# Attention: gates of the first unit applied in its exponentials, the policy's sums on ScalarE, and another order of the first loads

### What does this kernel compute?

```python
Q = (x @ wq.T + bq)...;  K = (x @ wk.T + bk)...;  V = (x @ wv.T + bv)...   # heads of 32
scores = einsum('bhqd,bhkd->bhqk', Q, K) / sqrt(32)       # then the causal mask, -1e9
xm = x.mean(axis=1)
policy_w = softmax(gelu(xm @ sw1.T + sb1) @ sw2.T + sb2)
hid = gelu(einsum('bd,pcd->bpc', xm, pw1) + pb1)
gates = softmax(einsum('bpc,phc->bph', hid, pw2) + pb2)
head_gates = einsum('bp,bph->bh', policy_w, gates)
attn = softmax(scores * head_gates[:, :, None, None])
out = einsum('bhqk,bhkd->bhqd', attn, V)...;  return out @ wo.T + bo
```

### Which lines change?

In unit 0 q is taken out with the constant scale and its own bias, without gates; the gates of its four heads go into a tile of their own (`gate0`) and scale unit 0's exponentials. The row sums of x for the policy come from ScalarE's accumulating output: for entry 0 from the activation that makes the high part anyway, for the other entries from a pass of its own, where VectorE had a reduction. SyncE now loads wk, x, wq, constants, masks, wv, w1; the bias of q and k is loaded on ScalarE's queue. In the plan the q products of unit 0 stand beside its k products.

```diff
-                and (n == "k" or has(("pol", 1 if b else 0, 10))))
+                and (n == "k" or u == 0 or has(("pol", 1 if b else 0, 10))))
...
-            put("ACT", work, 0.08 + 0.00083 * n, out, lambda: room(pf), lambda: pf.take(key))
+            put("ACT", work, (0.08 if u else 0.17) + 0.00083 * n, out, lambda: room(pf) and (u > 0 or has(("pol", 0, 9))),
+                lambda: pf.take(key))
...
-                                     lambda: after(3.4, lambda: put("DVE", ("sumx", b, k), 1.13, summed)),
+                                     lambda: after(3.4, lambda: put("ACT", ("sumx", b, k), 1.05, summed)),
...
-        for item, at in ([(("loadw", "wk"), 6.3)] + [(("loadx0", k), 8.0 + k) for k in range(4)]
-                         + [(("loadw1",), 15.5), (("loadw", "wv"), 17.0), (("loadw", "wq"), 20.0), (("consts",), 21.0), (("masks",), 23.0)]):
+        for item, at in ([(("loadw", "wk"), 6.3)] + [(("loadx0", k), 8.0 + 1.1 * k) for k in range(4)]
+                         + [(("loadw", "wq"), 14.5), (("consts",), 16.0), (("masks",), 18.0), (("loadw", "wv"), 19.0), (("loadw1",), 23.0)]):
...
+        flow.order["ACT"].append(("bqk",))
+        after(7.0, lambda: put("DVE", ("qbias",), 0.1))
...
-            first = {(0, "k"): -2.0, (1, "k"): -1.8, (0, "q"): -1.8}.get((u, n), u - 2) + QSPAN * i / 4
+            first = {(0, "k"): -3.0, (0, "q"): -3.0, (1, "k"): -1.8}.get((u, n), u - 2) + QSPAN * i / 4
...
-    WST = {"wk": 0, "wv": 1, "wq": 0, "wo": 1}
+    WST = {"wk": 0, "wq": 1, "wv": 0, "wo": 1}
...
+                    act.activation(xh[:, k, :], x0st[k], ACT.Copy, scale=XS, accum_out=xm[:, 0, k:k + 1]).then_inc(x_hi, 1)
+            elif kind == "sumx":
...
+                act.activation(stageb[i][:, :], stageb[i][:, :], ACT.Copy, scale=XS, accum_out=xm[:, b, k:k + 1]).then_inc(xm_act, 1)
...
-                dve.tensor_reduce(xm[:, b, k:k + 1], x, AXX, ALU.add).then_inc(xm_dve, 1)
...
-                if n == "q":
+                if n == "q" and u == 0:
+                    scale, bias = US * HD ** -0.5, qb0[:, 0:1]
+                    w.wait_ge(init_dve, 1)
+                elif n == "q":
                     scale, bias = qsc[:, b, g:g + 1], qbi[:, b, g:g + 1]
                     w.wait_ge(pol_dve, 24 if b == 0 else 48)
...
+                if u == 0:
+                    w.wait_ge(gate0_dve, 1)
+                    act.activation(Pf[pf.at[key]][:, off:512], pb[:, off:512], ACT.Exp, scale=gate0[:, j:j + 1]).then_inc(p_exp, 1)
+                else:
+                    act.activation(Pf[pf.at[key]][:, off:512], pb[:, off:512], ACT.Exp).then_inc(p_exp, 1)
...
+                    if r == 0:
+                        dve.tensor_copy(gate0[:, :], bank_of(it)[:, 128:132]).then_inc(gate0_dve, 1)
```

More of the change, by code:

```diff
@@ L540, in lo @@
                 done.add(("w1", name[1]) if name[0] == "w1" else ("splitw", name[0]))
-                if name[0] == "wv":
-                    put("SP", ("loadw", "wo"), 0.5, lambda: after(5.5, lambda: landed(("loadw", "wo"))))
+                if name[0] == "wq":
+                    put("SP", ("loadw", "wo"), 0.5, lambda: after(6.5, lambda: landed(("loadw", "wo"))))
             put("ACT", ("splitw", *name), 1.75, lambda: put("DVE", ("splitw", *name), 2.2, lo))
@@ L557, in lo @@
                         done.add(("splitx", 0))
-                        for i in range(4):
-                            put("DVE", ("sumx", 0, i), 1.13, lambda i=i: i == 3 and policy(0))
-                put("ACT", ("splitx", 0, k), 0.95, lambda: put("DVE", ("splitx", 0, k), 1.15, lo))
+                        policy(0)
+                put("ACT", ("splitx", 0, k), 1.05, lambda: put("DVE", ("splitx", 0, k), 1.15, lo))
             elif item[0] == "masks":
@@ L681, in attention_phase @@
     hgd = sb("hgd", [4, 4, 16], F32)
+    gate0, qb0 = sb("gate0", [P, 4], F32), sb("qb0", [P, 1], F32)
     gsel, gsc = sb("gsel", [P, 4, 16], F32), sb("gsc", [P, 4, 4], F32)
@@ L687, in attention_phase @@
     w1st = [flat(t).bitcast(F32).rearrange("p (a b) -> p a b", b=L) for t in (Oh, Ol)]
-    WST = {"wk": 0, "wv": 1, "wq": 0, "wo": 1}
+    WST = {"wk": 0, "wq": 1, "wv": 0, "wo": 1}
     x0st = [V[0][:, 2 * k:2 * k + 2, :].rearrange("p a b -> p (a b)") for k in range(4)]
-    cv_dve = ph.sem("cv_dve")
+    cv_dve, gate0_dve, bqk_in = ph.sems("cv_dve gate0_dve bqk_in")
     w_in = {n: ph.sem(f"{n}_in") for n in ("wk", "wq", "wv", "wo")}
@@ L703, in attention_phase @@
         "w_hi x_hi qk_act oc_act p_exp neg_act o_hi pol_act sd_act nw_hi")
-    w_lo, nw_lo, xm_dve, max_dve, nm2_dve, qk_lo, sum_dve, ri_dve, rr_dve, rt_dve, o_dve, wo_dve, bn_dve, ag_dve, rs_dve = ph.sems(
-        "w_lo nw_lo xm_dve max_dve nm2_dve qk_lo sum_dve ri_dve rr_dve rt_dve o_dve wo_dve bn_dve ag_dve rs_dve")
+    w_lo, nw_lo, xm_act, max_dve, nm2_dve, qk_lo, sum_dve, ri_dve, rr_dve, rt_dve, o_dve, wo_dve, bn_dve, ag_dve, rs_dve = ph.sems(
+        "w_lo nw_lo xm_act max_dve nm2_dve qk_lo sum_dve ri_dve rr_dve rt_dve o_dve wo_dve bn_dve ag_dve rs_dve")
     tn_act, pol_dve, cast_dve, init_dve, ws_dve = ph.sems("tn_act pol_dve cast_dve init_dve ws_dve")
@@ L712, in attention_phase @@
     LASTQK = num[("qk", B - 1, 3, "q", 0)]
-    NCONST = 16 * 12
+    NCONST = 16 * 11
     emptied = {"qk": qk_lo, "v": v_act, "max": max_dve, "maxend": neg_act, "sc": p_exp, "sum": o_dve, "wo": wo_dve, "bvo": bo_dve, "rv": rv_act}
@@ L727, in stage_free @@
         if key[0] == "m":
-            return xm_dve, num[("sumx", *key[1:])]
+            return xm_act, num[("sumx", *key[1:])]
         if key[0] == "c":
@@ L780, in sync @@
                 n = key[0]
-                if n == "wq":
+                if n == "wv":
                     w.wait_ge(w_lo, SPLITW[("wk",)])
                 if n == "wo":
-                    w.wait_ge(w_lo, SPLITW[("wv",)])
+                    w.wait_ge(w_lo, SPLITW[("wq",)])
                 sp.dma_start(wst[WST[n]], A[n].rearrange("(k p) o -> p k o", p=P)).then_inc(w_in[n], 16)
@@ L793, in sync @@
                                  (pw2[:, :, :], A["pw2T"].rearrange("(k p) c -> p k c", p=P)),
-                                 (b1[:, :], A["b1"]), (b2[:, :], A["b2"][0, :].partition_broadcast(4)), (bqk[:, :], A["bqk"]),
+                                 (b1[:, :], A["b1"]), (b2[:, :], A["b2"][0, :].partition_broadcast(4)),
                                  (bvT[:, :], A["bvT"]), (bo[:, :], A["bo"].partition_broadcast(P)),
@@ L845, in scalar @@
             kind, key = it[0], it[1:]
-            if kind == "splitw":
+            if kind == "bqk":
+                act.dma_start(bqk[:, :], A["bqk"]).then_inc(bqk_in, 16)
+            elif kind == "splitw":
                 n = key[0]
@@ L863, in scalar @@
                     w.wait_ge(x0_in[k], 16)
-                act.activation(xh[:, k, :], stageb[i][:, :] if b else x0st[k], ACT.Copy, scale=XS).then_inc(x_hi, 1)
+                if b:
+                    act.activation(xh[:, k, :], stageb[i][:, :], ACT.Copy, scale=XS).then_inc(x_hi, 1)
+                else:
+                    act.activation(xh[:, k, :], x0st[k], ACT.Copy, scale=XS, accum_out=xm[:, 0, k:k + 1]).then_inc(x_hi, 1)
+            elif kind == "sumx":
+                b, k = key
+                i = stage.at[("m", b, k)]
+                w.wait_ge(x_in[i], 16 * stage.turn[("m", b, k)])
+                act.activation(stageb[i][:, :], stageb[i][:, :], ACT.Copy, scale=XS, accum_out=xm[:, b, k:k + 1]).then_inc(xm_act, 1)
             elif kind == "nwhi":
@@ L911, in scalar @@
                     w.wait_ge(x_lo, 4)
-                    w.wait_ge(xm_dve, 4)
                 elif b == 1:
@@ L926, in scalar @@
                     scale, bias = US, bqk[:, 4 + g:5 + g]
-                    w.wait_ge(const_in, NCONST)
+                    w.wait_ge(bqk_in, 16)
                 w.wait_ge(qk_mm, num[it])
@@ L960, in scalar @@
                 p_free(w, key)
-                act.activation(Pf[pf.at[key]][:, off:512], pb[:, off:512], ACT.Exp).then_inc(p_exp, 1)
+                if u == 0:
+                    w.wait_ge(gate0_dve, 1)
+                    act.activation(Pf[pf.at[key]][:, off:512], pb[:, off:512], ACT.Exp, scale=gate0[:, j:j + 1]).then_inc(p_exp, 1)
+                else:
+                    act.activation(Pf[pf.at[key]][:, off:512], pb[:, off:512], ACT.Exp).then_inc(p_exp, 1)
             elif kind == "oc":
@@ L1008, in vector @@
                 dve.scalar_tensor_tensor(xl[:, k, :], x, XS, xh[:, k, :], ALU.mult, ALU.subtract).then_inc(x_lo, 1)
[L1009 to L1015, removed]
-                dve.tensor_reduce(xm[:, b, k:k + 1], x, AXX, ALU.add).then_inc(xm_dve, 1)
+            elif kind == "qbias":
+                w.wait_ge(bqk_in, 16)
+                dve.tensor_scalar(qb0[:, :], bqk[:, 0:1], HD ** -0.5, None, ALU.mult).then_inc(init_dve, 1)
             elif kind == "init":
@@ L1020, in vector @@
                 dve.tensor_scalar(bvh, bvs, XS, None, ALU.mult).then_inc(init_dve, 1)
```

(12 more changed lines are left out.)

### What does the profiler show before the change?

One profiled execution on the slowest core, in us unless ns is written; L12 is line 12 of the kernel. 1 busy time (PEld: TensorE's weight loads), 2 busy tenths in 40 slices (PEclk: granted clock), 3 DMA queues, 4 the chain that ended last, 5 costly groups with the idle time before them and its releaser, 6 DMA issues. The chain is left out here.

```text
span 1847.5 us, 37171 instructions
## 1 busy us (share of the span) xinstructions
PE 1691.6 (92%) x13410; PEld 763.6 (41%) x13426; DVE 1397.2 (76%) x3052; ACT 1048.5 (57%) x1861; POOL 1033.5 (56%) x988
## 2 busy tenths in 40 slices
PE   5898999989999999998787999999999998799996
PEld 2433344433433344333233555545455554444432
DVE  7687756777567866778774878788788777788798
ACT  5346555566556655566642457565465454555577
POOL 4049867677775886859862654555555555000044
PEclk9899999999999999999898999999999999899999
DMA  8302112221022311132324223232322131651275
GB/s 275 115 18 62 52 33 58 64 81 52 24 58 73 93 41 25 48 103 59 92 92 164 64 84 101 90 101 92 91 88 95 59 110 47 240 202 46 76 268 185
DMA packets 123039, 172.02 MB, mean 93 GB/s; under 512 B 22376, under 2 KB 73064, under 8 KB 121960
## 3 DMA queue, kind: packets, MB, share of 16 engines
q1 hardware_dynamic: 117336, 160.91, 27.2%
q10 hardware_dynamic: 5520, 8.73, 1.5%
HBM read 106.12 MB, written 38.14 MB: 78 GB/s over the span
## 5 line engine op out<-in xcount | busy, mean ns | idle before, releaser
L1149 DVE CUSTOM_DVE_ANT_0 a_mx<-a_mx,a_mqk 128x128 f32<-128x128 f32 (+3 forms) x512 | 241.9, 511 | 133.0 <-PE a_mx L1349 132.3
L961 ACT ACTIVATE a_P<-a_mx 128x512 f32<-128x512 f32 (+3 forms) x441 | 197.9, 496 | 141.6 <-PE a_mx L1367 77.6
L1232 POOL TENSOR_TENSOR a_P<-a_P 128x512 f32<-128x512 f32 (+3 forms) x189 | 185.1, 1005 | 118.5 <-PE a_o L1379 101.2
L1363 PE MATMUL a_mx<-a_Qs,a_Ks 128*128 128x512 f16 (+3 forms) x768 | 231.6, 335 | 21.2 <-ACT a_P L961 8.5
L1349 PE MATMUL a_mx<-a_Ks,a_Qs 96*128 96x512 f16 (+3 forms) x768 | 227.4, 333 | 10.9 <-issue 3.3
L961 ACT ACTIVATE share<-a_mx 128x512 f32<-128x512 f32 (+3 forms) x327 | 145.0, 490 | 105.1 <-PE a_mx L1367 59.3
L1232 POOL TENSOR_TENSOR a_P<-a_P,share 128x512 f32<-128x512 f32 (+3 forms) x199 | 184.5, 955 | 27.0 <-ACT share L961 18.5
L1152 DVE TENSOR_REDUCE a_nm<-a_mx 128x1 f32<-128x512 f32 x256 | 164.8, 683 | 31.7 <-PE a_mx L1349 30.9
L2261 PE MATMUL r_pj<-share,cth 128*128 128x512 f16 x672 | 169.5, 386 | 3.3 <-PEq L123 2.3
L2261 PE MATMUL r_pj<-r_xTh,share 128*128 128x512 f16 x512 | 158.9, 383 | 4.1 <-DVE r_xTl L2107 3.6
L3009 PE MATMUL f_pj<-f_xqT,f_wgu 128*128 128x512 bf16 x688 | 154.5, 379 | 1.6 <-DVE f_xqT L2893 0.8
(11 more groups left out here) (302 smaller groups left out, 4010.6 us busy)
## 6 DMA issues: line engine op xcount, KB each, us to landing
x_scratch<-rows SPq DMA_DIRECT2D x60, 256.0 KB, 2.3
rows<-x_scratch SPq DMA_DIRECT2D x56, 256.0 KB, 4.5
lead<-in_xT SPq DMA_DIRECT2D x24, 512.0 KB, 4.6
lead<-in_ctxT SPq DMA_DIRECT2D x38, 256.0 KB, 2.8
h_scratch<-f_h SPq DMA_DIRECT2D x3, 2816.0 KB, 9.1
f_h<-h_scratch SPq DMA_DIRECT2D x3, 2816.0 KB, 10.1
a_Ks<-a_kph SPq DMA_DIRECT2D x256, 32.0 KB, 1.9
a_Qs<-a_qph SPq DMA_DIRECT2D x256, 32.0 KB, 1.9
```

Of the source, the lines that this page charges most:

```text
L961: act.activation(Pf[pf.at[key]][:, off:512], pb[:, off:512], ACT.Exp).then_inc(p_exp, 1)
L1149: dve.tensor_tensor_reduce(bank_of(it)[:, 0:n], bank_of(it)[:, 0:n], mqk[:, 512 - n:512], 1.0, -3e38, ALU.add, ALU.max, nm[:, col:col + 1] ...
L1232: pool.tensor_tensor(total[:, off:512], total[:, off:512], Pf[pf.at[key]][:, off:512], ALU.add).then_inc(add_pool, 1)
L1363: m = pe.matmul(pb[:, off:512], Ks[s][:, j, kt * P:(kt + 1) * P], Qs[s][:, j, qb * 512 + off:(qb + 1) * 512], start=True, stop=not diag)
```

### How fast was the old version?

| | |
|---|---|
| time, median of 3 (lowest, highest) | 1848.45 us (1844.42, 1850.4) |
| profiled execution: its time, its span | 1849.26 us, 1847.5 us |
| TensorE busy, share of the span | 1691.6 us, 92% |
| VectorE | 1397.2 us, 76% |
| ScalarE | 1048.5 us, 57% |
| GpSimd | 1033.5 us, 56% |
| mean granted TensorE clock | 0.971 |

### What happened to the run time?

Change in run time: -0.81%.

The changed kernel takes 1833.04 us (median of 5; 1829.74 to 1835.42). Against runs of the kernel before on the same chip (1848.45 us) the ratio is 0.9919, with a 95% interval of 0.9903 to 0.9935: 15.4 us faster.

The account below looks back on a forecast made before the run. TensorE was taken as the limit across the whole span, but not where the change acts. Of 15 us of its waste 12 were counted: 1848.45 - 12 = 1836 us, 8 times in 10 between 1824 and 1848.

Parts of the forecast that it names:

- The chain: Unit 0's q waits for gates (50.39 us), then behind unit 1's k pieces in SyncE's queue; first leaves at 70.28.
- from about 45 to 50: Unit 0's maxima: predicted start in us after the change, against 73.51 before.
- from about 90: Unit 0's exponentials: predicted start in us after the change, against 113.86 for the first one before.
- q can follow k at once: Unit 0: query weights are loaded second, so q comes directly after k, its pieces ahead of unit 1's; no separate size.
- Some 25 us earlier, but it isn't all won: Unit 0's exponentials: lead of some 25 us, but TensorE's products done ahead remain to do, so its waste bounds the gain.
- the bound of 15 us of waste: TensorE in four stages: 10.2 us idle plus about 4.7 us lost to low clock; 12 us counted as gain.
- The additions on GpSimd: Rival: earlier exponentials meet GpSimd's additions, which hold ScalarE back behind unit 0; time about 1850; no chance of its own.
- The late wv: Rival at wv's later load: gaps of its own turn the 12 us into waits; about 1850; no chance of its own.
- The late policy weights: Rival at the policy weights' load: gaps of their own turn the 12 us into waits; about 1850; no separate chance.
- where VectorE limits the maxima: Maxima: new gaps expected there, one reason for counting 12 of the 15 us; no separate size.
- The sums that leave VectorE help there: Policy row sums moved off VectorE: expected to help where VectorE limits the maxima; no separate size.
- A few us: ScalarE: expected cost of unit 0's scaled exponentials and the sums, which it was said to have to spare.

### Why was the prediction right, and which of its steps were not?

**The main cause.** The kernel gained 15.4 us (ratio 0.9919, 0.9903 to 0.9935) because the q pieces of the first unit leave SyncE's queue at 42.7 instead of 70.3 us, so that its first exponential comes at 96.7 instead of 113.9 us; all later units keep this lead. Two edits do most of it: q of the first unit placed ahead of the second unit's k, and q freed of the gates. Moving only the place, by one number in the plan that puts q ahead on ScalarE and in SyncE's queue alike, gave 1838.74 us (0.9959). Freeing q alone gave nothing: 1851.43 us (1.0022), with the first exponential at 113.86 us as before. The two together, without the new sums and loads, gave 1836.80 us (0.9938). Putting only the gates back into the changed kernel gave 1841.10 us (0.9976). In the traces, one profiled execution each, the first exponential and the negated maxima of the last unit move together, and the time follows but for its noise:

| kernel | first exponential, us | last unit's maxima, us | ratio of the time |
|---|---|---|---|
| before | 113.86 | 901.15 | 1 |
| before, q freed | 113.86 | 900.89 | 1.0022 |
| before, q placed ahead | 106.03 | 891.12 | 0.9959 |
| before, q freed and placed ahead | 103.68 | 888.85 | 0.9938 |
| changed, gates back on q | 105.22 | 889.88 | 0.9976 |
| changed, sums back on VectorE | 100.02 | 886.33 | 0.9924 |
| changed, loads in the old order | 97.72 | 882.82 | 0.9917 |
| changed | 96.70 | 882.65 | 0.9919 |

**The chain was read right, its weights were not.** The prediction named both links, gates complete at 50.4 us and a place behind the second unit's k pieces, and said that the change takes the gates off. In the kernel before, the gates were not the wait that ended last. They were ready at 50.5 us, and q was taken out at 54.6 because ScalarE, in its fixed order, was first to take out the second unit's k, which waited for the copies of the first unit's k. These rows of the kernel before show it (ScalarE's timeline):

```profile
53.45 0.69 ACT L932 ACTIVATE a_kph<-a_mx,a_bqk 128x512 f16<-128x512 f32 x1 [6.08 <-DMA a_Ks<-a_kpl]
54.03 0.65 ACT L933 ACTIVATE a_mx<-a_mx,a_bqk 128x512 f32<-128x512 f32 x1
54.60 0.78 ACT L932 ACTIVATE a_qph<-a_mx,a_qbi,a_qsc 128x512 f16<-128x512 f32 x1
```

The idle time of 6.08 us ends with a DMA of the k pieces, not with the gates, and q follows without a wait. Its low part was split off by 56.8 us, and the first piece left at 70.3: 13.5 us went in SyncE's queue. Only with q's place changed do the gates become the last wait: ScalarE's idle time of 0.99 us ahead of q then ends with them.

**The maxima "from about 45 to 50" and the exponentials "from about 90"** came at 54.0 and 96.7 us. That "q can follow k at once" held on ScalarE, which took q out at 31.1 us; its first piece then stood behind the first unit's own k pieces and loads of x, and left SyncE's queue 11.7 us later. The first pieces were there ahead of the maxima: four of them left between 42.7 and 45.3 us. But in TensorE's fixed order products of the second unit's k and of v stand ahead of the maxima, and but for a gap of 0.9 us it was busy with them from 41 us up to the first one:

```profile
47.23 0.38 PE L1276 MATMUL a_mx<-share,a_wkh 128*128 128x512 f16 x1
47.44 0.59 PE L1276 MATMUL a_mx<-a_wvh,share 128*128 128x512 f16 x2
...
53.75 0.38 PE L1276 MATMUL a_mx<-a_wvl,share 128*128 128x512 f16 x1
53.97 0.22 PE L1365 MATMUL a_mx<-a_Ks,a_Qs 96*128 96x128 f16 x1
```

With the loads in the old order the pieces left at 48.0 us and the maxima began at 54.2, which says the same: here the pieces were no longer what was waited for.

**"Some 25 us earlier, but it isn't all won"** was too high in size, and its second half is not borne out: the first exponential came 17.2 us earlier, and the last unit's maxima 18.5 us. Between the two profiled executions 17.0 us were won; the ratio's interval of 12 to 18 us can't tell a loss of the lead from none. Behind the attention the code is the same, but it took 865.1 us in the profile of before and 868.3 us in that of after, so the lead at its start, 20.3 us, shrank there. The step that was mis-sized is the bound of 15 us of waste, of which 12 were counted. It was added up over four stages before the first exponential. Those gave back only 5.5 us; taken up to the first exponential, idle TensorE and the low clock fell by 8 us, and in the 103 us after it by 6 us more (estimates from the stages' busy times and clocks). TensorE was idle there for 11.3 us before; the 36 matmuls that the kernel before had done ahead of the first exponential fall into this stage now, and it is no longer for them (103.3 against 103.1 us). So 12 was near 15.4 partly by luck: a place that was left out made up for one that gave less.

**The rivals.** The additions on GpSimd did not turn the lead into waits: the lead is 17.7 us at the first unit's maxima, falls to 13.8 us at the third, and is 18.5 us at the last. The late wv did open a gap of 2.1 us, which ends at 26.7 us (0.3 us in the kernel before). The late policy weights opened none on balance: TensorE's waits for the policy's chain add up to 6.5 us, the longest 3.8 us up to 40.9, where they were 7.6 us before. Both are among the 9.8 us of idle time that are left before the first exponential. New gaps "where VectorE limits the maxima", a reason for counting 12 of the 15, did not show: of the waits of TensorE's matmuls up to the first exponential none ends with a result of the maxima on VectorE, where 1.7 us did before; 1.0 us ends with the copy of the negated maxima. The gates came at 51.5 us, long before they were needed.

**Sums and loads.** "The sums that leave VectorE help there": with the sums back on VectorE the first exponential came 3.3 us later, but the time was 1834.49 us (0.9924, 0.9907 to 0.9942), which the measurement can't tell from the changed kernel. "A few us" for ScalarE were 15.2 us of busy time (1048.5 to 1063.7 us), and VectorE was relieved of 14.4. With the old order of the loads, the bias still early, it was 1832.79 us (0.9917), so the early query weights were not needed. Yet the order and the gates without either gave 1836.80 us (0.9938, 0.9922 to 0.9955). Its interval overlaps that of the full change, though in the traces the last unit's maxima come 6.2 us later; so whether sums, loads and the earlier bias together are worth 2 to 4 us of the time stays open. The free q has the same spread: worth 0.57% beside the new sums and loads, and 0.21%, within the noise, beside the old. Open too is why the free q alone was 0.2% slower: in its profile the block behind the attention began at 980.1 us, 2.3 us sooner than in the kernel before, but the same code then took 870.9 instead of 865.1 us.

### What carries over to other kernels?

When a result that is late passes through a queue that issues in order, look at what stands ahead of it there before removing what it depends on: here the dependency came off for nothing until the place was changed, and the place alone was worth half. A lead that is won ahead of a stage bound by one engine can be kept to the end. To size the gain here, that engine's idle time and lost clock had to be counted on both sides of the point that moved: 8 us ahead of it and 6 us behind. Where the order of every engine is fixed ahead, follow each of them: q stood behind another unit's k on ScalarE and on SyncE alike.

### What else the runs showed of the hardware

SyncE itself was the narrow place of this chain: in the kernel before it issued almost without a break from 43.1 to 70.3 us, while q's first piece stood ready at 56.8. A copy of a piece of 32 KB holds it for 0.59 us (median); three copies make one head's half (1.9 us) and sixteen of these a unit's q and k (30 us). The Trainium skill, "DMA: Bandwidth & Descriptors", section "Issuing engines are not separate DMA queues", says that issuing from several engines saves only the time to initiate a DMA, "which is usually small relative to the DMA itself". Here it is not small: 0.59 us beside 1.9 us from issue to landing (median of the q pieces before), and it is paid one after another. What a second issuing engine would give here was not tried.

An exponential of 128x512 with its scale read from a tile takes 0.69 us (median), one with a constant scale 0.60. Back to back they overlap a little: one starts every 0.57 us with the scale from a tile (six in 3.57 us) and every 0.49 us with a constant (six in 3.05 us). The Trainium skill, "ScalarE: Activation LUTs", section "What ACT_TABLE_LOAD costs", puts each such operand at about 93 ns, and the trace agrees with 0.09 us in length and 0.08 us from start to start.

A small scaling on VectorE took 0.42 us in the kernel before and 3.77 us after. The rows of the kernel after:

```profile
18.70 3.51 POOL L1234 MEMSET a_Ks<- 1x4096 f16 x1
...
18.73 3.77 DVE L1034 TENSOR_SCALAR a_on<-a_bvT 128x512 f16<-128x512 f32 x1
```

It began just behind a memset on GpSimd and ended 0.3 us after it. With the gates back it began at 21.00 and took 1.49 us, with the sums back at 21.83 and 0.67 us: all three ended at 22.5 us, 0.3 us after that same memset. The Trainium skill, "SBUF — State Buffer", section "Who interferes with whom", says that a scaling on VectorE can need the ports that it shares with GpSimd, and that the later of the two then waits for the other's whole instruction; the three ends agree with that. What the 3 us cost here was not tried.
